# Rows of C read from SBUF, spread by DMA through HBM, in place of a broadcast by matmuls into PSUM

**Profile.** How to read it: one execution, slowest core, us unless ns; L and a number is a source line. 1 busy time by engine, 2 the same in 40 slices (tenths; PEclk the granted TensorE clock), 3 DMA queues, 4 the chain that set the end, 5 groups by cost and what they waited for, 6 DMA issues and landing times.

```text
span 887.7 us, 12333 instructions
## 1 busy us (share of the span) xinstructions
PE 710.7 (80%) x4058; PEld 592.8 (67%) x4058; DVE 704.4 (79%) x965; ACT 628.4 (71%) x944; POOL 593.0 (67%) x374
## 2 busy tenths in 40 slices
PE   2353665669979996999779987999799968897975
PEld 2143454558867785778767876778677857786774
DVE  2489987889989999799979997999799997844241
ACT  4764666678788968897789779787889487526313
POOL 3178956866787869776968687777968567515312
PEclk9575856889979999899989997999899997998996
DMA  2441111111111112121111211121112111000000
GB/s 46 111 163 51 65 57 59 48 49 48 61 45 41 61 39 57 41 67 50 49 49 43 66 48 48 41 69 40 45 49 60 49 31 40 13 1 1 13 1 13
DMA packets 35185, 42.79 MB, mean 48 GB/s; under 512 B 7457, under 2 KB 17074, under 8 KB 35122
## 3 DMA queue, kind: packets, MB, share of 16 engines
q1 hardware_dynamic: 35122, 42.00, 15.5%
HBM read 39.63 MB, written 2.36 MB: 47 GB/s over the span
## 4 chain that ended last, share of the span: by engine, by line
PE 44%; DVE 24%; issue 12%; POOL 10%; ACT 9%; DMA 0%; DVEq 0%; ACTq 0%; POOLq 0%
DVE state L923 10%; PE work L1110 7%; PE work L1112 7%; PE work L1111 7%; PE y_ps L1203 5%; PE work L1252 4%; DVE state L930 3%; POOL inflow L380 3%; POOL in_lo L535 3%; PE y_ps L1186 2%; PE c_ps L1194 2%; PE work L1239 2%; POOL wide L526 2%; ACT dA L701 1%; PE work L1221 1%
## 5 line engine op out<-in xcount | busy, mean ns | idle before, releaser
L380 POOL TENSOR_TENSOR inflow<-dtu,b_all 128x1024 f32<-128x1024 f32 x127 | 311.7, 2457 | 119.0 <-DVE state L923 85.8
L923 DVE TENSOR_TENSOR_SCAN state<-dA,inflow 128x1024 f32<-128x1024 f32 x128 | 292.4, 2285 | 18.7 <-ACT dA L701 16.1
L1203 PE MATMUL y_ps<-ident,state 128*128 128x128 f32 x1024 | 152.5, 298 | 30.5 <-DVE state L930 30.5
L930 DVE TENSOR_TENSOR state<-state,c_ps 128x1024 f32<-128x1024 f32 x128 | 155.5, 1215 | 20.9 <-PE c_ps L1194 19.7
L1203 PEld LDWEIGHTS y_ps<-ident,state 128*128 128x128 f32 x1024 | 134.9, 156 | 47.1 <-DVE state L930 36.3
L700 ACT ACTIVATE dA<-dt,decay_c 128x512 f32<-128x512 f32 x128 | 88.0, 688 | 94.5 <-DVE state L923 90.0
L1110 PE MATMUL work<-in_hi,wzh_hi 128*128 128x512 f32 x256 | 105.4, 412 | 4.6 <-POOL in_lo L535 4.5
L1112 PE MATMUL work<-in_lo,wzh_hi 128*128 128x512 f32 x256 | 101.1, 395 | 0.0
L1111 PE MATMUL work<-in_hi,wzh_lo 128*128 128x512 f32 x256 | 100.9, 394 | 0.0
L701 ACT ACTIVATE dA<-dt,decay_c 128x511 f32<-128x511 f32 x128 | 86.2, 673 | 0.0
L1194 PE MATMUL c_ps<-xd,pick 128*128 128x512 f32 x128 | 62.8, 491 | 25.0 <-DVE state L930 24.4
(11 more groups left out here) (163 smaller groups left out, 1562.0 us busy)
## 6 DMA issues: line engine op xcount, KB each, us to landing
b_all<-b_scratch SPq DMA_DIRECT2D x128, 256.0 KB, 3.1
x_tok<-in_x SPq DMA_DIRECT2D x8, 256.0 KB, 3.8
out_x<-x_tok SPq DMA_DIRECT2D x8, 256.0 KB, 3.7
wide<-in_Wz SPq DMA_DIRECT2D x1, 1024.0 KB, 7.3
wide<-in_Wh SPq DMA_DIRECT2D x1, 1024.0 KB, 9.5
skip_f<-in_W SPq DMA_DIRECT2D x2, 256.0 KB, 5.4
dtu<-in_W_in SPq DMA_DIRECT2D x1, 256.0 KB
b_scratch<-gated SPq DMA_DIRECT2D x8, 32.0 KB, 1.8
```

The lines of the kernel that those rows point to most:

```text
L380: eng.tensor_tensor(inflow[:, n % 2, :, :], dtu[:, :, :], b_all[:, n % RING, :].unsqueeze(1).broadcast_to([P, HALVES, SEQ]), ALU.mult).the ...
L923: dve.tensor_tensor_scan(flat(state[:, g % 3, :, :]), flat(dA[:, :, :]), flat(inflow[:, n % 2, :, :]), 0.0, ALU.mult, ALU.add).then_inc(s_ ...
L930: dve.tensor_tensor(state[:, g % 3, :, :], state[:, g % 3, :, :], c_ps[:, :].unsqueeze(1).broadcast_to([P, HALVES, SEQ]), ALU.mult).then_i ...
L1203: last = pe.matmul(y_region(j, h), state[:, g % 3, h, cols(j)], ident[:, :], is_transpose=True, start=False, stop=(n == STATE - 1), skip_g ...
```

**Old kernel.**

- time, median of 3 (lowest to highest): 898.15 us (897.51 to 898.35)
- the profiled execution: time, span: 889.54 us, 887.7 us
- busy in the span: PE 80%, DVE 79%, ACT 71%, POOL 67%, weight loads (PEld) 67%
- chain that ended last, by engine: PE 44%, DVE 24%, issue 12%, POOL 10%, ACT 9%
- chain, by line: DVE state L923 10%, DVE state L930 3%, POOL inflow L380 3%, PE c_ps L1194 2%
- DMA: b_all 128 x 256 KB, 3.1 us from issue to landing; q1 15.5% of 16 engines

**Reference program.**

```python
x_dbl = u @ W_x
dt_r = x_dbl[..., :DT_RANK]
Bm = x_dbl[..., DT_RANK:DT_RANK + D_STATE]
Cm = x_dbl[..., DT_RANK + D_STATE:]
dt = jax.nn.softplus(dt_r @ W_dt + b_dt)
def step(hstate, inp):
    dt_s, B_s, C_s, u_s = inp
    dA = jnp.exp(dt_s[..., None] * A)
    hstate = dA * hstate + (dt_s * u_s)[..., None] * B_s[:, None, :]
    y = jnp.einsum('bdn,bn->bd', hstate, C_s)
    return (hstate, y)
y = ys + u * Dskip
y = y * jax.nn.silu(z)
return x + y @ W_out
```

**Patch.** The 16 rows of C are stored to HBM with the 16 rows of B (64 KB a row of x in place of 32), and each is brought back, spread over the partitions, by a DMA of its own into one of two buffers `c_all`. `mix_read` takes it from there. The matmuls of `mix_cn`, the bank `c_ps` and the matrix `pick` go, and `xd` has one buffer in place of two. B's ring has three buffers in place of four. The slots of all other operations on the four compute engines stay as they were. The diff also rewrites the loops for units of less than a whole row (`tok`, `tl`, `tiles`); with the units given here each is a whole row, so these ranges are the full ones.

```diff
-RING = 4
+B_RING, C_RING = 3, 2
-        xd = sb("xd", [P, 2, SEQ], F32R)
+        xd = sb("xd", [P, SEQ], F32R)
-        b_all = sb("b_all", [P, RING, SEQ])
-        b_dram = nc.dram_tensor("b_scratch", [2, STATE, SEQ], F32).ap()
+        b_all, c_all = sb("b_all", [P, B_RING, SEQ]), sb("c_all", [P, C_RING, SEQ])
+        bc_dram = nc.dram_tensor("bc_scratch", [2, 2 * STATE, SEQ], F32).ap()
-        c_ps = pb("c_ps", [P, SEQ])
...
             def b_load(b, n):
-                wait(sp, s_inflow, STATE * b + n - RING + 1)
...
+                g = STATE * b + n
+                wait(sp, s_inflow, g - B_RING + 1)
+                sp.dma_start(b_all[:, g % B_RING, tok(b)], bc_dram[b % 2, n, tok(b)].partition_broadcast(P)
+                             ).then_inc(s_bring[g % B_RING], 16)
+
+            def c_load(b, n):
+                g = STATE * b + n
+                wait(sp, s_read, g - C_RING + 1)
+                sp.dma_start(c_all[:, g % C_RING, tok(b)], bc_dram[b % 2, STATE + n, tok(b)].partition_broadcast(P)
+                             ).then_inc(s_cring[g % C_RING], 16)
...
+            for b in range(N):
+                for n in range(STATE):
+                    if n + B_RING < STATE:
+                        b_load(b, n + B_RING)
+                    elif b + 1 < N:
+                        if n + B_RING == STATE:
+                            b_store(b + 1)
+                        b_load(b + 1, n + B_RING - STATE)
+                    if n + C_RING < STATE:
+                        c_load(b, n + C_RING)
+                    elif b + 1 < N:
+                        c_load(b + 1, n + C_RING - STATE)
+                    if n == 1 and b + 2 < N:
+                        load_x(b + 2)
...
             def mix_read(b, n):
                 g = STATE * b + n
                 dve.wait_ge(s_scan, g + 1)
-                dve.wait_ge(s_cps, g + 1)
-                dve.tensor_tensor(state[:, g % 3, :, :], state[:, g % 3, :, :],
-                                  c_ps[:, :].unsqueeze(1).broadcast_to([P, HALVES, SEQ]), ALU.mult
+                dve.wait_ge(s_cring[g % C_RING], 16 * (g // C_RING + 1))
+                wait(dve, s_carry, carried(b, n))
+                dve.tensor_tensor(state[:, g % 3, :, tok(b)], state[:, g % 3, :, tok(b)],
+                                  c_all[:, g % C_RING, tok(b)].unsqueeze(1).broadcast_to([P, HALVES, TO[b] - FROM[b]]), ALU.mult
                                   ).then_inc(s_read, 1)
...
-            def mix_cn(b, n):
-                if n == 0:
-                    evacuated(pe, b, "xdbl")
-                wait(pe, s_read, STATE * b + n)
-                pe.matmul(c_ps[:, :], pick[:, n:n + 1].broadcast_to([P, P]), xd[:, b % 2, :], start=True, stop=True
-                          ).then_inc(s_cps, 1)
```

More of the change, by code:

```diff
@@ L26 @@
 FB = FF // P
-RING = 4
+B_RING, C_RING = 3, 2
 LN_EPS = 1e-5
 RMS_EPS = 1e-8
-ONE_ROW = STATE + RANK
+ONE_ROW = RANK
 LOW = 32
 B_AT = 64
+UNITS = (
+    (0, 0, 512, 0), (1, 0, 512, 16), (2, 0, 512, 32), (3, 0, 512, 48), (4, 0, 512, 64), (5, 0, 512, 80), (6, 0, 512, 96), (7, 0, 512, 112),
+)
+N = len(UNITS)
+ROW, FROM, TO = (tuple(unit[k] for unit in UNITS) for k in range(3))
 FIRST, LAST = -2, ROWS + 3
@@ L116 @@
[L116 to L120, removed]
[3 rows of a table removed]
@@ new lines @@
+    ("POOL", "a.sum1", 0): 21.25, ("POOL", "base", 0): -11, ("POOL", "conv1", 0): -10.5,
+    ("POOL", "conv2", 0): -10.25, ("POOL", "conv3", 0): -10, ("POOL", "d.rms", 0): 43.75,
+    ("POOL", "h_lo", 0): -8, ("POOL", "in_lo0", 0): 27.25, ("POOL", "inflow", 0): -2, ("POOL", "keep1", 0): 33,
+    ("POOL", "keep2", 0): 33.5, ("POOL", "root1", 0): 18.5, ("POOL", "root", 0): -15.25,
[7 rows of a table added]
+    ("ACT", "h_tok", 7): -17.25, ("ACT", "hi2", 7): 25.75, ("ACT", "in0", 7): 27.5, ("ACT", "in1", 7): 27.5,
+    ("ACT", "in2", 7): 27.5, ("ACT", "in3", 7): 27.75, ("ACT", "in4", 7): 28.75, ("ACT", "in5", 7): 28.75,
@@ new lines @@
+    ("ACT", "in6", 7): 33.5, ("ACT", "in7", 7): 34.5, ("ACT", "silu_u", 7): -10.5, ("DVE", "a.ms", 7): 22.75,
+    ("DVE", "d.ms", 7): 45.25, ("DVE", "d.out", 7): 47, ("DVE", "dtu", 7): -2, ("DVE", "factors1", 7): 18.75,
+    ("DVE", "factors3", 7): 38, ("DVE", "gate", 7): 16.5, ("DVE", "hid0", 7): 32.75, ("DVE", "hid1", 7): 33.5,
[3 rows of a table added]
+    ("DVE", "norm", 7): -25.5, ("DVE", "stats3", 7): 35, ("DVE", "x1", 7): 17, ("DVE", "x3", 7): 34.75,
[10 rows of a table added]
+    ("POOL", "conv1", 7): -12.25, ("POOL", "d.rms", 7): 44.75, ("POOL", "d.sum1", 7): 44.5,
@@ L140 @@
+    ("POOL", "d.sum2", 7): 44.5, ("POOL", "d.sum3", 7): 44.75, ("POOL", "in_lo0", 7): 27.75,
+    ("POOL", "in_lo3", 7): 30, ("POOL", "inflow", 7): -1.5, ("POOL", "keep0", 7): 33.25,
+    ("POOL", "keep1", 7): 34, ("POOL", "keep3", 7): 35, ("POOL", "root3", 7): 43.5, ("POOL", "root", 7): -21.75,
     ("POOL", "x2b", 7): 30.75,
 }
+START = [unit[3] for unit in UNITS]
+STEP = [(end - first) / SEQ for _, first, end, _ in UNITS]
 def times(eng, at):
-    return {op: [STATE * b + MOVED.get((eng, op, b), at[op]) for b in range(ROWS)] for op in at}
+    return {op: [START[b] + MOVED.get((eng, op, b), at[op]) for b in range(N)] for op in at}
@@ L148, with has @@
+def has(p, b):
+    return {"zin0": FROM[b] < SEQ // 2, "zin1": TO[b] > SEQ // 2}.get(p, b == 0 or p not in ONCE)
 POOL_ON, ACT_ON, DVE_ON, PE_ON = (times("POOL", POOL_AT), times("ACT", ACT_AT), times("DVE", DVE_AT),
@@ L158, in due @@
 def due(r, s, on, n=0):
-    return [b for b in range(ROWS) if on[b] + n == STATE * r + s]
+    return [b for b in range(N) if on[b] + n * STEP[b] == STATE * r + s]
 def latest(r, s, on):
@@ L172, in sequence @@
                 for b in due(r, s, PE_ON[p]):
-                    if b == 0 or p not in ONCE:
+                    if has(p, b):
                         order[BANK[p]].append((p, b))
@@ L179, with mark, tok, tl @@
 MARK = {pb: i + 1 for k in range(BANKS) for i, pb in enumerate(SEQUENCE[k])}
+def mark(p, b):
+    p = p.split("+")[0]
+    while b >= 0 and (p, b) not in MARK:
+        b -= 1
+    return MARK[p, b] if b >= 0 else 0
+def tok(b):
+    return slice(FROM[b], TO[b])
+def tl(b):
+    return slice(FROM[b] // P, TO[b] // P)
+def tiles(b):
+    return range(FROM[b] // P, TO[b] // P)
 def build(nc, x, gamma, beta, W_in, W_conv, b_conv, W_x, W_dt, b_dt, A_log, Dskip, W_out,
@@ L197, in build @@
         ones = sb("ones", [P, P])
-        minus_half = sb("minus_half", [P, 8])
-        plus_half = sb("plus_half", [P, 8])
-        pick = sb("pick", [P, STATE], F32R)
+        minus_half = sb("minus_half", [P, 2, TILES])
+        plus_half = sb("plus_half", [P, 2, TILES])
         diag = sb("diag", [P, HALVES, P])
@@ L241, in build @@
         gated = sb("gated", [P, HALVES, SEQ])
-        b_row = gated[:, 0, :]
+        carry = sb("carry", [P, STATE, HALVES])
+        bc_rows = gated[B_AT:B_AT + 2 * STATE, 0, :]
         x1_tok, x2_tok, x3_tok = (sb(n, [P, TILES, D]) for n in ("x1_tok", "x2_tok", "x3_tok"))
@@ L293, in build @@
         s_passed = sem("passed")
-        s_pick, s_diag = sem("pick_ready"), sem("diag_ready")
+        s_diag = sem("diag_ready")
         s_expA, s_A = sem("exp_A"), sem("A_ready")
@@ L310, in build @@
         s_dt, s_dtu, s_zero = sem("dt_ready"), sem("dtu_ready"), sem("zero_ready")
-        s_bstored, s_bring = sem("b_stored"), [sem("b_ring%d" % k) for k in range(RING)]
-        s_y0, s_cps = sem("y_started"), sem("c_full")
+        s_bstored, s_bring = sem("b_stored"), [sem("b_ring%d" % k) for k in range(B_RING)]
+        s_cring = [sem("c_ring%d" % k) for k in range(C_RING)]
+        s_y0 = sem("y_started")
         s_dA, s_inflow, s_scan, s_read, s_acc = (sem("decay_ready"), sem("inflow_ready"), sem("scan_done"),
                                                  sem("read_ready"), sem("acc_done"))
-        s_gtok = sem("gated_tok_ready")
+        s_gtok, s_carry = sem("gated_tok_ready"), sem("carry_kept")
         s_full = [sem("work_full%d" % k) for k in range(BANKS)]
@@ L336, in full @@
             p = p.split("+")[0]
-            if 0 <= b < ROWS:
-                eng.wait_ge(s_full[BANK[p]], MARK[p, b])
+            wait(eng, s_full[BANK[p]], mark(p, b))
         def evacuated(eng, b, p):
-            if 0 <= b < ROWS:
-                eng.wait_ge(s_evac[BANK[p]], MARK[p, b])
+            wait(eng, s_evac[BANK[p]], mark(p, b))
         def read_by(eng, r, s, *products):
@@ L368, in mix_conv @@
                 eng.wait_ge(s_conv, (TAPS - 1) * b + s - 1)
-            eng.tensor_tensor(u[:, :, s:SEQ], u[:, :, s:SEQ], tapped[s - 1][:, :, 0:SEQ - s], ALU.add
+            low = max(FROM[b], s)
+            eng.tensor_tensor(u[:, :, low:TO[b]], u[:, :, low:TO[b]], tapped[s - 1][:, :, low - s:TO[b] - s], ALU.add
                               ).then_inc(s_conv, 1)
@@ L379, in mix_inflow @@
             wait(eng, s_scan, g - 1)
-            eng.tensor_tensor(inflow[:, n % 2, :, :], dtu[:, :, :],
```

(160 more changed lines are left out.)

111 lines of the change are left out of this document (49 added, 62 removed), and 49 rows, old and new, of tables (MOVED, PE_AT).

**After the run.** Change in run time: +7.2%.

The changed kernel takes 962.09 us (median of 4 runs, 959.29 to 965.66) against 897.83 us for the kernel before beside it: a ratio of 1.0724, 95% interval 1.0683 to 1.0766, so it is 7.2% slower. The profiled execution took 962.07 us, with a span of 960.3 us.

A forecast was written before the change was run, and what follows sets the result against it. No engine was given much slack; TensorE's gates and VectorE's scans and reads set the ends in turn. 898 - 20 (matmuls of C) + 70 (held reads) = 948 us, 8 times in 10 within 908 to 995.

The forecast's parts named there:

- The removal of C's matmuls: On TensorE: 128 matmuls (62.8 us) go, and with them 19.7 us of the read's wait for c_ps; 20 us off.
- The DMAs of C and B's shorter ring: Loads: C's two buffers leave over 5 us against 3.1 to land, B's third buffer suffices; nothing counted.
- The mutual stop: VectorE with two SBUF operands and GpSimd seem to shut each other out by whole instructions; two scans took 4.44 for 2.46 us.
- the rival: At the read: only scans and casts shut GpSimd out, a plain multiply doesn't; 878 us; chance of any faster result 0.13.
- The price of the stop: At the read: 0.65 x 1.2 = 0.8 us, 100 us over 128 reads; a third falls into TensorE's gates, 70 stay.
- The check: Per row: GpSimd's 67.6 us and 16 x 1.215 = 19.4 us of reads, one after the other, fill 87 of 88 us.

**Why the prediction was right in its direction and short in its size.**

**The main cause.** The read multiplies two tensors, and the change moved the second from PSUM to SBUF. While VectorE runs an instruction with two SBUF operands, a GpSimd instruction that reads SBUF and would run beside it stands still, and the other way round. With only this operand moved, in the kernel before, the time rose from 895.70 to 975.69 us; with only this operand moved back, in the changed kernel, it fell to 879.44 us, 1.7% below the kernel before, with all the DMAs of C still running. The operand is worth 80.0 us on the first path and 80 to 83 on the second (962.09 - 879.44 = 82.65; by the two ratios, (1.0724 - 0.9826) x 895.7 = 80.4), and the rest of the change is a gain of 16.3 us. The two measured apart, 897.83 - 16.26 + 79.99 = 961.6 us, give the changed kernel's 962.09.

**How the stop works.** In the trace of the changed kernel 56 of 128 reads take 1.26 to 3.38 us, and all of them begin while GpSimd runs; all end 1.08 to 1.09 us after the end of the GpSimd instruction that they met, where a multiply by itself takes 1.22 and the other 72 took 1.19 to 1.24. So the engine that comes second waits for the other and then does its own. The Trainium skill, page "SBUF — State Buffer", in its section "Who interferes with whom", states that "A DVE instruction with two SBUF inputs contends with a GpSimd instruction that reads SBUF". By that rule the read and the inflow, which reads two tensors from SBUF, collide, and the trace agrees: the read's mean rose from 1215 to 1781 ns, the inflow's from 2457 to 2839. The Trainium skill, in the section "SBUF: two separate sides" of the same page, adds that whichever starts first has the shared ports for its whole instruction and the other fully blocks. The ends of the 56 reads agree with this, but five other reads do not: they began in the last 0.24 to 0.78 us of a GpSimd power of 128 x 8 elements, as the profile draws it, and took 1.21 to 1.23 us. For such an instruction the stop ended before its drawn end.

**Step by step.**

- The removal of C's matmuls was put at 20 us, from the chain's 2% share and the read's wait of 19.7 us. Left out with nothing in their place, and with B's ring of three, they gave 18.5 us (16 to 21), so this term held.
- The DMAs of C and B's shorter ring were counted as nothing. With C's DMAs left out, and the read's second operand in PSUM, the kernel was 2.2 us faster than with them, so counting nothing for them was nearly right. A DMA of C lands in a median of 3.3 us and one of B in 3.6 (3.1 before). What the shorter ring costs by itself was not measured; it is inside the 18.5 us.
- The mutual stop was read from a scan with both operands in SBUF, which took 4.44 us for two in place of 2.46 when it met GpSimd. That holds. Whether a plain multiply does the same was left open, as the rival that would have made the change a gain at 878 us, because no multiply with two SBUF operands was said to overlap GpSimd in the trace of the kernel before. That reading was wrong. One multiply of 128 x 4 (`offset`, median 0.16 us) took 2.23 us beside a GpSimd add, and a comparison with a subtraction on 128 x 512, which is no scan and no cast, took 2.73 us beside an inflow and 0.75 alone (timeline before):

```profile
68.93 2.53 POOL L380 TENSOR_TENSOR inflow<-dtu,b_all 128x1024 f32<-128x1024 f32 x1
69.29 2.73 DVE L863 SCALAR_TENSOR_TENSOR mixed<-mixed,thr,keep 128x512 f32<-128x512 f32 x1
...
85.11 0.75 DVE L863 SCALAR_TENSOR_TENSOR mixed<-mixed,thr,keep 128x512 f32<-128x512 f32 x1
...
140.18 2.34 POOL L369 TENSOR_TENSOR u<-u,gelu_d 128x1022 f32<-128x1022 f32 x1 [0.32 <-ACT gated L650]
140.30 2.23 DVE L976 SCALAR_TENSOR_TENSOR offset<-mv,scale 128x4 f32<-128x4 f32 x1
```

So the trace before already spoke against the rival. The large multiply is held too, and the kernel with its second operand in PSUM and no DMAs of C, at 877.21 us, shows what the rival would have been.
- The price of the stop was mis-sized. The prediction let 65% of the reads wait 1.2 us, 100 us in all, and kept 70 of them. In fact 56 of 128 reads (44%) were held, each by about 72.4 / 56 = 1.29 us, 72.4 us in all. What had no term in the sum is the other direction: the reads also hold GpSimd, whose busy time rose by 111.1 us (593.0 to 704.1), 48.2 of them on the inflow, and the inflow feeds the next scan. Together the two directions cost 80 to 83 us in place of 70, so the time came out at 962 and not at 948 us; what each direction cost by itself was not measured. That the sum came within 14 us is in part luck: with 72.4 us of held reads and the same 70% kept, 51 us, it would have given 929 us, so too many held reads made up for most of the direction that was missing.
- The check that the reads and GpSimd's work fill 87 of a row's 88 us rested on a wrong row. The same pair of scans lies at 426.31 and at 521.27 us before, so a row took 95.0 us, and 88 was only the length of the stretch that was read, from 453 to 541 us. After, two reads at the same place in the row lie at 435.66 and 541.24, 105.6 us apart: 10.6 us a row.

**Where the time went in the profile.** The two engines that are held show no wait for each other; waits grow only behind them (TensorE's for the read at the transposes from 30.5 to 64.8 us, ScalarE's for the scan from 90.0 to 132.9). VectorE's idle time before the read fell from 20.9 to 1.5 us, its busy share rose from 79 to 81%, and GpSimd's from 67 to 73%, so a look at shares alone would call both engines better used. The cause shows only when the mean of an unchanged operation is held against that of the kernel before, and when the single durations fall into two groups.

**The clock.** The mean granted clock of TensorE fell from 0.894 of full speed before to 0.854 after. In the five profiles it goes with the time that TensorE was idle, and not with the matmuls of C: 0.894 with 177 us idle in the kernel before; 0.894 with 188 and 0.883 with 192 where the operand lay in PSUM, without and with the DMAs of C; 0.867 with 234 in the kernel before with only the operand in SBUF; 0.854 with 244 in the changed kernel. That the idle time lowers the clock is not shown by this. In the kernel before with only the operand moved, the same 4058 matmuls were busy for 742.8 us in place of 710.7. How much of the 80 us runs through the clock was not parted from the rest.

**What to carry to other kernels.**

Before an operand moves from PSUM to SBUF, count the SBUF operands that the VectorE instruction then has: a second one makes it and a GpSimd instruction that reads SBUF take turns. Here taking 128 matmuls off TensorE was worth 18 us, and the place of one operand cost 80. In a kernel whose GpSimd is busy two thirds of the time, a broadcast through TensorE into PSUM can be the cheap way, since it buys VectorE and GpSimd the right to run side by side.

**What the runs showed of the hardware that was not expected.**

- The stop holds for GpSimd's smallest instructions too. A power of 128 x 4 elements (line 516 before, 564 after) had a mean of 1007 ns before and 1808 after. In the timeline after, one of them begins 0.17 us into a read and takes 1.92 us:

```profile
505.39 1.23 DVE L997 TENSOR_TENSOR state<-state,c_all 128x1024 f32<-128x1024 f32 x1
505.56 1.92 POOL L564 TENSOR_TENSOR root<-vv,minus_half 128x4 f32<-128x4 f32 x1 [3.42 <-DVE vv L1029]
```

- GpSimd instructions with one tensor operand are held as well: the `keep` of 128 x 512, made from one tensor, rose from a mean of 636 to 824 ns; five of its 32, each begun during a read, took 1.58 to 1.61 us.
- A held engine need not be next in turn. In the kernel before with only the operand in SBUF, one read began at 389.54 us during an inflow, let a GpSimd add and a second inflow go ahead of it, and took 5.80 us.
- 128 more DMAs of 256 KB, 76.59 MB in place of 43.01, moved the median time by 2.2 us (0.3%) and the means of the read (1213 and 1214 ns) and of the inflow (2462 and 2462 ns) not at all.
